# Attention scores taken bank by bank, with fewer filler products, in a transformer stage

## The edit

Scores, largest values and exponentials are handled one bank at a time. TensorE writes the even heads' bank at the old place in the slot, and the odd heads' bank behind the transposes of the layer norms' results; each waits only for the exponentials of its own bank. VectorE takes the largest values in two instructions of two heads each, and the semaphores of the largest values and of the exponentials count twice per tile. The filler products become 32 (from 16) ahead of the stage and 2 (from 6) in each slot.

```diff
--- before.py
+++ after.py
@@ -796,13 +796,15 @@
                                               bias=q_bias[:, l, n:n + 1])
                     last.then_inc(q_out, 1)
                 for l, t, i in vit_tiles(g, 2):
-                    act.wait_ge(peak_ready, i + 1)
                     if i >= 3:
                         act.wait_ge(pT_ready, i - 2)
-                    for h in range(HEADS):
-                        last = act.activation(P[i % 3][:, h, :], psS[0:T, h // 2, h % 2 * T:(h % 2 + 1) * T], ACT.Exp,
-                                              bias=peak[i % 3][:, h:h + 1], accum_out=mass[i % 3][:, 0, h:h + 1])
-                    last.then_inc(exped, 1)
+                    for odd in range(2):
+                        act.wait_ge(peak_ready, 2 * i + 1 + odd)
+                        for n in range(2):
+                            h = 2 * odd + n
+                            last = act.activation(P[i % 3][:, h, :], psS[0:T, odd, n * T:(n + 1) * T], ACT.Exp,
+                                                  bias=peak[i % 3][:, h:h + 1], accum_out=mass[i % 3][:, 0, h:h + 1])
+                        last.then_inc(exped, 1)
                 for l, c, j in vit_chunks(g, GELU_AT):
                     act.wait_ge(h1_ready, j + 1)
                     if j >= 2:
@@ -866,23 +868,25 @@
             fold_weights(3)
             pe.wait_ge(folded_out, LAYERS)
             pe.wait_ge(w_spread, LAYERS)
-            keep_busy(psQ, 16)
+            keep_busy(psQ, 32)
+
+            def scores(odd, l, t, i):
+
+                if i:
+                    pe.wait_ge(exped, 2 * i - 1 + odd)
+                pe.matmul(psS[0:T, odd, 0:2 * T], mask_left[:], mask_right[:, 0:2 * T], start=True, stop=False,
+                          skip_group_check=True)
+                j, at = l * CHUNKS + t // CT, t % CT * T
+                k = slice(DH * odd, DH * odd + DH)
+                for n in range(2):
+                    pe.matmul(psS[0:T, odd, n * T:(n + 1) * T], q[i % 2][k, n, :], hT[j % 3][k, at:at + T],
+                              start=False, stop=(n == 1), skip_group_check=True).then_inc(s_ready, 1)
 
             for g in slots:
                 for l, t, i in vit_tiles(g, 2):
                     pe.wait_ge(q_out, i + 1)
-                    keep_busy(psQ, 6)
-                    if i:
-                        pe.wait_ge(exped, i)
-                    for odd in range(2):
-                        pe.matmul(psS[0:T, odd, 0:2 * T], mask_left[:], mask_right[:, 0:2 * T], start=True, stop=False,
-                                  skip_group_check=True)
-                    j, at = l * CHUNKS + t // CT, t % CT * T
-                    for h in range(HEADS):
-                        k = slice(DH * (h % 2), DH * (h % 2) + DH)
-                        pe.matmul(psS[0:T, h % 2, h // 2 * T:(h // 2 + 1) * T], q[i % 2][k, h // 2, :],
-                                  hT[j % 3][k, at:at + T], start=False, stop=(h >= 2), skip_group_check=True)\
-                            .then_inc(s_ready, 1)
+                    keep_busy(psQ, 2)
+                    scores(0, l, t, i)
                 for l, c, j in vit_chunks(g, T1_AT):
                     pe.wait_ge(xh1_ready, j + 1)
                     if j:
@@ -904,6 +908,8 @@
                     for n in range(vit_size(c)):
                         last = pe.transpose(psT[0:D, n * T:(n + 1) * T], xh2[j % 2][:, n, :], ident[:])
                     last.then_inc(t2_ready, 1)
+                for l, t, i in vit_tiles(g, 2):
+                    scores(1, l, t, i)
                 for l, t, i in vit_tiles(g, 4):
                     pe.wait_ge(p_ready, i + 1)
                     if i:
@@ -1047,16 +1053,17 @@
 
             for g in slots:
                 for l, t, i in vit_tiles(g, 3):
-                    dve.wait_ge(exped, i + 1)
+                    dve.wait_ge(exped, 2 * i + 2)
                     ch.step(dve.reciprocal(mass[i % 3][:, 1, :], mass[i % 3][:, 0, :]))
                     ch.settle()
                     dve.tensor_tensor(P[i % 3][:], P[i % 3][:], spread(mass[i % 3][:, 1, :], 2, T), ALU.mult)\
                         .then_inc(p_ready, 1)
                 for l, t, i in vit_tiles(g, 2):
-                    dve.wait_ge(s_ready, HEADS * (i + 1))
-                    dve.tensor_reduce(peak[i % 3][:].rearrange("p (o n) -> p o n", o=2),
-                                      psS[0:T, :, 0:2 * T].rearrange("p o (n k) -> p o n k", n=2),
-                                      AX.X, ALU.max, negate=True).then_inc(peak_ready, 1)
+                    for odd in range(2):
+                        dve.wait_ge(s_ready, HEADS * i + 2 * odd + 2)
+                        dve.tensor_reduce(peak[i % 3][:, 2 * odd:2 * odd + 2],
+                                          psS[0:T, odd, 0:2 * T].rearrange("p (n k) -> p n k", n=2),
+                                          AX.X, ALU.max, negate=True).then_inc(peak_ready, 1)
                 for l, t, i in vit_tiles(g, 6):
                     dve.wait_ge(o_ready, i + 1)
                     dve.tensor_tensor(X[:, t, :], X[:, t, :], psO[0:T, 0:D], ALU.add)\
```

## The computation

```python
for i in range(DEPTH):                       # 4 layers, 4 heads of 64
    h = _ln(x, attn_ln_g[i], attn_ln_b[i])
    q, k, v = jnp.split(h @ Wqkv[i], 3, axis=-1)
    ...
    a = jax.nn.softmax(jnp.einsum('bhqd,bhkd->bhqk', q, k) * scale, axis=-1)
    o = jnp.einsum('bhqk,bhkd->bhqd', a, v)
    ...
    x = x + o @ Wo[i] + bo[i]
    h = _ln(x, ff_ln_g[i], ff_ln_b[i])
    x = x + jax.nn.gelu(h @ W1[i] + b1[i], approximate=False) @ W2[i] + b2[i]
```

## The kernel as it stood

| What | Value |
|---|---|
| median of three runs | 1693.66 us (1691.89 to 1697.82) |
| the profiled execution's own time | 1699.15 us |
| its span in the profile | 1697.2 us |
| transformer stage in steady state | about 440 to 820 us of the span |
| busy over the whole span | PE 1246.9, DVE 1030.5, ACT 737.5, POOL 465.5 us |

### Profiler output for the unedited kernel

One profiled execution on the slowest core, in us unless ns is written; L12 is line 12 of the kernel. 1 busy time (PEld: TensorE's weight loads), 2 busy tenths in 40 slices (PEclk: granted clock), 3 DMA queues, 4 the chain that ended last, 5 costly groups with the idle time before them and its releaser, 6 DMA issues. The chain is left out here.

```text
span 1697.2 us, 24827 instructions
## 1 busy us (share of the span) xinstructions
PE 1246.9 (73%) x8222; PEld 893.5 (53%) x8223; DVE 1030.5 (61%) x1958; ACT 737.5 (43%) x1273; POOL 465.5 (27%) x537
## 2 busy tenths in 40 slices
PE   2999999806899999999726999646767666676520
PEld 1655568606677777777514777434544444454410
DVE  7999937632466656665645565265656655555438
ACT  3999994000466666667301666122222222222200
POOL 0000000020011101000122121257767776776410
PEclk9999999655999999999655999767878888887765
DMA  9567440021000000000020222201101111116640
GB/s 209 86 101 123 75 76 1 1 45 44 1 1 1 2 2 1 2 1 1 8 53 9 53 53 63 53 9 11 11 10 11 11 11 10 11 11 9 8 190 38
DMA packets 103633, 59.88 MB, mean 35 GB/s; under 512 B 40274, under 2 KB 102306, under 8 KB 102690
## 3 DMA queue, kind: packets, MB, share of 16 engines
q1 hardware_dynamic: 91746, 51.55, 14.6%
q0 software_dynamic: 11520, 5.18, 6.0%
q10 hardware_dynamic: 288, 2.10, 0.4%
HBM read 47.35 MB, written 12.50 MB: 35 GB/s over the span
## 5 line engine op out<-in xcount | busy, mean ns | idle before, releaser
L1761 PE MATMUL psum_r<-spread_val,hot_f 128*128 128x320 f32 x704 | 279.9, 554 | 153.6 <-DVE spread_val L1906 153.6
L1654 POOL DMA_INDIRECT gathered<-src_table,node x360 | 344.3, 956 | 146.9 <-issue 106.0
L1761 PEld LDWEIGHTS psum_r<-spread_val,hot_f 128*128 128x128 f32 x704 | 162.0, 242 | 224.4 <-issue 198.2
L1694 ACT ACTIVATE hot_f<-hot_b 128x1024 f32<-128x1024 bf16 x45 | 91.5, 2033 | 330.5 <-PE psum_r L1761 329.3
L757 POOL TENSOR_TENSOR stat_v<-stat_v,half_v 119x4 f32<-119x4 f32 x45 | 45.3, 1007 | 426.9 <-DVE stat_v L1023 426.9
L386 PE MATMUL acc_e<-by_col,w_ext 96*66 96x256 f32 x512 | 123.0, 387 | 25.2 <-ACT by_col L344 24.8
L344 ACT ACTIVATE by_col<-pix 96x2048 f32<-96x2048 f32 x32 | 125.5, 3921 | 30.5 <-DMA pix<-in_x_dram 25.3
L347 ACT ACTIVATE sq_col<-pix 96x2048 f32<-96x2048 f32 x32 | 126.0, 3936 | 4.7 <-PE acc_e L389 4.7
L1906 DVE TENSOR_TENSOR spread_val<-hot_tok_r,psum_r 128x1280 f32<-128x1280 f32 x88 | 126.8, 1481 | 0.0
L389 PE MATMUL acc_e<-sq_col,pick_sq 96*66 96x256 f32 x512 | 120.6, 381 | 2.2 <-ACT sq_col L347 1.6
L821 PE MATMUL psQ_v<-mask_right_v,mask_left_v 128*119 128x476 bf16 x472 | 114.0, 380 | 4.3 <-ACT q_v L795 3.0
(11 more groups left out here) (389 smaller groups left out, 2491.5 us busy)
## 6 DMA issues: line engine op xcount, KB each, us to landing
pix<-in_x_dram SPq DMA_DIRECT2D x96, 256.0 KB
expert_out<-eo_f SPq DMA_DIRECT2D x16, 392.0 KB
eo_m<-expert_out SPq DMA_DIRECT2D x1, 6272.0 KB
gathered<-src_table,node POOLq DMA_INDIRECT x360, 2.4
hidden<-H SPq DMA_DIRECT2D x16, 98.0 KB
hid<-hidden SPq DMA_DIRECT2D x1, 1568.0 KB
out_dram<-hid SPq DMA_DIRECT2D x1, 1568.0 KB, 5.1
dst<-in_L_ffn_edge_index_dram ACTq DMA_DIRECT2D x1, 1024.0 KB
```

Source lines behind the costliest of these rows:

```text
L1654: pool.indirect_dma_start(gathered[n][:, k, :], None, src_table, bass.IndirectOffsetOnAxis(ap=node[n][:, k:k + 1].bitcast(U32), axis=0))\
L1694: act.activation(hot_f[n][:], hot_b[n][:].rearrange("p i k -> p k i"), ACT.Copy).then_inc(cast, 1)
L1761: last = pe.matmul(psum[:, bass.ds(place, WIN * TF)], hot, spread_val[s][:, base:base + WIN * TF], start=False, stop=False, skip_group_che ...
```

## A guess before measuring

TensorE carries nearly everything in the transformer stage, with a loop through ScalarE binding in plain slots. Gains of 3 and 23 us less 6 us net 20 us, so 1674 us, range 1645 to 1708.

## Measured

The edit cost 11.9% of the run time.

| | before | after |
|---|---|---|
| median of five runs | 1697.82 us (1691.89 to 1754.5) | 1915.18 us (1883.54 to 2073.66) |
| ratio, 95% interval | | 1.119 (1.112 to 1.125) |
| span of the profiled execution | 1697.2 us | 2071.8 us |
| first to last product of probabilities and values (psO) | 381.7 us | 610.8 us |

A forecast was written before the change was run, and what follows sets the result against it.

The forecast's parts named there:

- four fewer free 0.91 us of TensorE a slot: Transformer stage: four fewer filler products, about 0.23 us each, free 0.91 us of TensorE a slot, 69 us over 76 tiles.
- 0.1 us to win in a plain slot: Slots without layer norm transposes: even scores start earlier, but probability transposes await normalising; 30 slots at 0.1 us give 3 us.
- 46 fuller slots give about 0.5 us each: Slots with layer norm transposes beside odd exponentials, or without TensorE waits, where fillers come off directly: 23 us in all.
- the forecast 20 us: Net gain forecast for the transformer stage: 3 us and 23 us won, 6 us given back.
- The 0.15 us for two reductions in place of one: VectorE's largest values: splitting the reduction adds an estimated 0.15 us, felt in half of the slots, 6 us back.
- my strongest way to the other side: Transformer stage: fewer fillers lower TensorE's clock in a quarter of slots, losing 45 us, about 1718 us; slower given 0.24.

## Review

### Why the prediction was wrong

The main cause: TensorE's clock fell to 1.2 GHz soon after the start of the transformer stage and stayed there to its end, so the stage took 610.8 us in place of 381.7. What kept it down is the new order of the mask and score products, together with the fewer filler products. The change takes the score products of the even and the odd heads apart, and these had been running at the same time in the two halves of TensorE's array: by turns they start 7 ns apart and the eight records of all four heads take 0.68 us, while four of the even heads alone take 0.67. The kernel before and three made from it show the effect of each part. With six fillers and the heads by turns, the kernel before itself, the stage took 381.7 us. With two fillers and the heads by turns it took 390.4. With six fillers and one bank after the other it took 422.1, at full clock throughout (1740.15 us for the kernel against 1696.05). With both it took 627.9, at half clock (2005.02 us). And with the changed kernel's mask and score products put back at one place and behind one wait, the heads by turns, it took 1698.91 us in place of 1915.18. Why the order decides whether the clock comes back is open.

Point by point:

- I forecast 1674 us and faster; it took 1915.18. The first step that failed was "four fewer free 0.91 us of TensorE a slot". The change gives 0.74 us back at once: the block of masks and scores grew from 0.95 to 1.69 us. The prediction counts the score products as moved and puts nothing for making them longer. Of the 0.74 us, 0.41 is the second pair of heads, no longer beside the first, and 0.33 the additional changes between mask and score products. The Trainium skill, in "TensorE: Matmul & The Clock Gate", Part 3, "The mechanism", says that products on different row groups of the array overlap in time. The traces agree: 0.68 us for eight records, 0.67 for four. The Trainium skill, in "TensorEngine Tiling (Array Packing)", "Gotcha 1: PSUM Pressure", adds that row tiles that work at once write to different PSUM banks. This kernel has the even heads in one bank and the odd in another, and no run here puts both in one.
- "0.1 us to win in a plain slot" named the right limit: the transposes of the probabilities also need VectorE's normalising, whichever bank's scores start early. But even that 0.1 us was not won. At full clock the plain slot, from one tile's reciprocal to the next, went from 4.36 us to 4.42, a little lost.
- "46 fuller slots give about 0.5 us each" didn't come. Over eight tiles at full clock the changed kernel needs 37.00 us against 37.17. And the fillers had mostly filled gaps: two in place of six in the kernel before gave 36.74 us, 0.05 us a tile. So even with the heads kept by turns little of the forecast 20 us was there: that kernel, with the largest values and exponentials by bank, took 1698.91 us against 1696.05.
- The 0.15 us for two reductions in place of one was near, though no row was given for it: at full clock both together take mostly 0.71 to 0.76 us against 0.65. It decided nothing, since with them and the exponentials by bank the kernel still takes 1698.91 us.
- The clock was my strongest way to the other side, and it was mis-sized. I gave it a quarter of the slots, a loss of 45 us and a time of 1718. The price of a slot was near, 7.4 us of work forecast and 7.83 us a slot measured; the number of slots was wrong. The low clock took all but about the first nine, and the stage went from 381.7 to 610.8 us. I priced it by the fillers taken away and missed the order of the scores, which decides whether the clock stays down. At full clock the changed kernel lost nothing over the eight tiles that it ran there (37.00 us against 37.17), so nearly all of the 217.4 us is lost to the clock.

On the clock itself, the Trainium skill says in "TensorE: Matmul & The Clock Gate", Part 1, "What's actually happening", that the array goes to the full 2.4 GHz once it has been busy for a while. By that the stage should soon have been back at 1.00. In the changed kernel it was not: from 540 to 1060 us TensorE was busy 40.00 us of every 40, and the clock stayed at 0.50 to the end of the stage. In the kernel before with two fillers it came back only after some 44 us of the same. The measurement decides. What in the order keeps the clock down is not shown: no run measured it apart from the time that the products take.

Left open too: what brings the half clock of the expert stage, which the change doesn't touch. It took 157.9 us before and 276.5 in the profiled run of the changed kernel. But it took 157.3 us behind a transformer stage wholly at half clock (order and fillers changed in the kernel before), and 197.8 us behind one at full clock (six fillers in the changed kernel), so the clock of the transformer stage alone doesn't decide it.

### What to carry to other kernels

In this kernel products that contract over 64 rows were paired by where they stand in the stream. Keep one on rows 0 to 63 next to one on rows 64 to 127, as the heads by turns here, and look at the time of the block, not at the number of its instructions, when moving them. Filler products that lie in waits cost little, here 0.05 us a tile for four of them, so taking them out wins little and can cost the clock; compare the time of the loop with and without them at full clock before counting their time as gain. When a change thins out TensorE's work, price the whole stage at half clock, not a part of it.

### What the runs showed of the hardware that I had not expected

- In the changed kernel a granted clock of 0.50 lasted from 540 to 1060 us with TensorE busy 40.00 of every 40 us, and the change of the clock back to 1.00 near 910 us in the kernel with 16 fillers at the head came with no pause before it.
- In the changed kernel the longest wait of TensorE between 455 us and the fall of the clock at 505 us was 1.04 us.
- Executions of one kernel scatter widely: 1714.79 to 1968.98 us with four fillers a slot and the scores by bank, and the kernel before beside it, with six, from 1697.39 to 1843.48 us. With the heads by turns, and largest values and exponentials by bank, two a slot gave 1691.96 to 1700.42 us, although its clock was 0.83 from 440 to 480 us.
